# Expert output biases through one transpose and four row tiles; last tiles' gate weights in a product of their own behind the pair table

**Profile.** The page is one execution under the profiler, slowest core; times in us unless marked ns, Lnnn a source line. Parts: engine busy times, 40 slices in busy tenths (PEclk is TensorE's granted clock), DMA queues, the critical chain, the costliest instruction groups (busy, mean ns, idle before and its releaser), DMA issues.

```text
span 1282.9 us, 29679 instructions
## 1 busy us (share of the span) xinstructions
PE 1241.2 (97%) x12214; PEld 709.7 (55%) x12214; DVE 868.7 (68%) x1663; ACT 718.6 (56%) x942; POOL 257.9 (20%) x258
## 2 busy tenths in 40 slices
PE   8989999999999999999999999999999998999998
PEld 5454444555444455544445554444456566877787
DVE  5978888766787967688886768894365685223234
ACT  4557777766677867677776667778433330112120
POOL 3321212211111211111211111202011243122210
PEclk9989999999999999999999999999999997999999
DMA  7833673443365553344663433421020006999993
GB/s 222 133 50 54 87 171 51 73 61 58 58 105 120 80 72 60 51 57 100 127 85 51 56 51 57 73 28 52 8 67 1 2 30 238 394 395 397 390 403 112
DMA packets 49735, 150.17 MB, mean 117 GB/s; under 512 B 16945, under 2 KB 23105, under 8 KB 41665
## 3 DMA queue, kind: packets, MB, share of 16 engines
q1 hardware_dynamic: 45440, 136.68, 45.1%
q0 software_dynamic: 2432, 7.11, 1.8%
q10 hardware_dynamic: 1728, 4.49, 1.0%
HBM read 89.78 MB, written 7.08 MB: 76 GB/s over the span
## 4 chain that ended last, share of the span: by engine, by line
PE 87%; DVE 5%; ACT 4%; issue 2%; POOL 1%; DMA 1%; ACTq 0%; DVEq 0%; POOLq 0%
PE psum L638 21%; PE psum L620 15%; PE psum L598 11%; PE psum L512 7%; PE psum L531 6%; PE psum L1068 5%; PE psum L1096 5%; ACT wts L1158 2%; PE psum L1093 2%; PE psum L1062 2%; PE psum L716 2%; DVE part_max L1398 2%; PE psum L836 1%; PE psum L710 1%; PE psum L666 1%
## 5 line engine op out<-in xcount | busy, mean ns | idle before, releaser
L1408 DVE TENSOR_REDUCE part_max<-psum 128x1 f32<-128x512 f32 x952 | 610.2, 686 | 165.9 <-PE psum L598 164.3
L1158 ACT ACTIVATE wts<-psum 128x1024 f32<-128x1024 f32 x512 | 515.7, 1023 | 93.0 <-PE psum L620 92.2
L638 PE MATMUL psum<-wts,vals 128*17 128x256 f32 x4096 | 317.3, 385 | 0.0
L620 PE MATMUL psum<-queries,keys 51*128 51x256 f32 x2048 | 261.4, 333 | 7.9 <-ACT wts L1158 7.0
L620 PEld LDWEIGHTS psum<-queries,keys 51*128 51x128 f32 x2048 | 158.4, 185 | 199.5 <-issue 141.5
L598 PE MATMUL psum<-keys,queries 51*128 51x512 f32 x1024 | 227.7, 440 | 10.2 <-ACT wts L1158 6.0
L638 PEld LDWEIGHTS psum<-wts,vals 128*17 128x17 f32 x4096 | 69.5, 95 | 120.4 <-issue 96.2
L598 PEld LDWEIGHTS psum<-keys,queries 51*128 51x128 f32 x1024 | 97.1, 184 | 29.5 <-DVE part_max L1398 11.3
L1876 POOL CAST key_high<-key_low 128x1024 fp32r<-128x1024 f32 x31 | 32.1, 1037 | 396.7 <-ACT key_low L1165 392.5
L531 PE MATMUL psum<-wv,ctx_in 64*128 64x256 f32 x768 | 101.4, 394 | 3.1 <-ACT key_low L1165 1.8
L1328 ACT ACTIVATE hid<-psum,b1s 128x128 f32<-128x128 f32 (+1 forms) x124 | 31.6, 350 | 113.4 <-PE psum L1068 77.0
(11 more groups left out here) (256 smaller groups left out, 1028.5 us busy)
## 6 DMA issues: line engine op xcount, KB each, us to landing
keys<-key_high SPq DMA_DIRECT2D x256, 128.0 KB, 4.3
w1s<-in_W SPq DMA_DIRECT2D x31, 1024.0 KB
w2s<-in_W SPq DMA_DIRECT2D x31, 1024.0 KB
keys<-key_low SPq DMA_DIRECT2D x128, 128.0 KB, 6.1
ctx_in<-in_ctxT SPq DMA_DIRECT2D x12, 768.0 KB, 8.7
ctx_in<-in_ctxT ACTq DMA_DIRECT2D x4, 768.0 KB, 12.5
rows_y<-in_zeros SPq DMA_DIRECT2D x1, 2048.0 KB, 8.9
queries<-query_high SPq DMA_DIRECT2D x60, 32.0 KB, 5.0
```

The costliest lines, as they stand in the source:

```text
L620: m = e.matmul(bank(S_BANKS[S_NO["s", n] % 2] + i)[:, hh * SEQ:(hh + 1) * SEQ], keys[64 * i:64 * i + STK, hh, c, at:at + P], queries[g % 3 ...
L638: i = e.matmul(bank(O_BANK)[32 * j:32 * j + VW, 0:SEQ], vals[:, t, h * VW:(h + 1) * VW], wts[n % NW][:, j * SEQ:(j + 1) * SEQ], start=(t = ...
L1158: i = e.activation(wts[n % NW], s_bank(job, 2), ACT.Exp, scale=QSCALE)
L1408: e.reduce_max(part_max[g % 2][:, hq, c:c + 1], bank(M_BANKS[n % 3]), AX_X).then_inc(dve_max, 1)
```

**Starting point.**

| | before |
|---|---|
| time, median of 3 runs | 1286.49 us (1284.54 to 1287.15) |
| profiled execution: own time, span | 1284.67 us, 1282.9 us |
| TensorE busy | 1241.2 us (97%) |
| VectorE, ScalarE, GpSimd busy | 868.7, 718.6, 257.9 us |
| chain that ended last | TensorE 87%, VectorE 5%, ScalarE 4% |
| granted clock of TensorE, 1072 to 1074 us | 1.00 |
| the same, 1074 to 1076, 1076 to 1084 us | 0.61, 0.50 |
| the same, 1088 to 1090, 1090 to 1092 us | 0.53, 0.62 |

**Reference program.**

```python
logits = jnp.einsum('bsd,de->bse', tensor, Wr) + br
probs = jax.nn.softmax(logits, axis=-1)
topv, topi = jax.lax.top_k(probs, NUM_SELECTED)          # 2 of 16
gate = jnp.sum(jax.nn.one_hot(topi, NUM_BANKS) * topv[..., None], axis=-2)
h = jax.nn.relu(jnp.einsum('bsd,edh->bseh', tensor, W1) + b1)   # 256 -> 1024
y = jnp.einsum('bseh,ehm->bsem', h, W2) + b2                    # 1024 -> 256
out = jnp.einsum('bse,bsem->bsm', gate, y)
x = x + out
```

**Modification.** The gates of all eight token groups are turned by one transpose (8 x 16 columns are 128 rows) instead of eight, and copied to SBUF as 128 x 128 instead of 16 x 1024. b2 is laid out by the host so that a product with 32 rows gives the biases of two token groups at once: four products of 32 rows and 512 columns, each on its own rows of the array, instead of eight of 16 rows and 256 columns, and all four now before the pair table. The gate columns of the last two tiles leave the pair table's product and come from sixteen products of 4 columns behind it; GpSimd builds the pair columns first and the gate columns last. VectorE adds the biases before it takes up the gate weights. At the end the second weighing stands before the last tile's result, and the additions of the late rows are placed among the weighings in another order. The fills become 30 before the pair table and 56 behind the gate products, instead of 32.

```diff
--- before.py
+++ after.py
@@ -295,7 +295,7 @@
         xn3 = s3.tile("xn3", (TT, EMB))
         wr = s3.tile("wr", (KE, BANKS))
         br = s3.tile("br", (BANKS,))
-        b2 = s3.tile("b2", (EMB,))
+        b2 = s3.tile("b2", (2 * EMB,))
         bank_no = s3.tile("bank_no", (BANKS,))
         round_up = s3.tile("round_up", (2,))
         place_row = s3.tile("place_row", (1,))
@@ -359,7 +359,7 @@
         s4 = Space(nc, routed)
         gate = s4.tile("gate", (TT, BANKS))
         gtmp = s4.tile("gtmp", (TT, BANKS))
-        gT = s4.tile("gT", (TOK,))
+        gT = s4.tile("gT", (P,))
         filled = s4.tile("filled", (2, BANKS), I32)
         tiles_i = s4.tile("tiles_i", (2, BANKS), I32)
         tiles = s4.tile("tiles", (2, 2 * BANKS))
@@ -451,6 +451,7 @@
             "pe_gT", "act_gT", "pe_b2", "dve_b2", "dve_out", "st_o")
         ld_y = [semaphore(f"ld_y{b}") for b in range(BATCH)]
         st_zero, dve_late, dve_chosen, pe_late = semaphores("st_zero", "dve_late", "dve_chosen", "pe_late")
+        pe_lategate = semaphore("pe_lategate")
 
         def k_landed(f):
 
@@ -999,33 +1000,28 @@
                              start=False, stop=(d == TT - 1))
             i.then_inc(pe_rank, 1)
 
-            def turn_gates(some):
-                e.wait_ge(pool_gate, 1)
-                for i in some:
-                    t = e.matmul(bank(6 + i // 4)[0:BANKS, (i % 4) * P:(i % 4 + 1) * P], gate[:, i], identf,
-                                 start=True, stop=True)
-                return t
-
-            def biases(some):
-                for i in some:
-                    t = e.matmul(bank(B2_BANKS[i // 2])[:, i % 2 * EMB:(i % 2 + 1) * EMB], gT[0:BANKS, i * P:(i + 1) * P],
-                                 b2[0:BANKS], start=True, stop=True)
-                    if i % 2:
-                        t.then_inc(pe_b2, 1)
 
             keep_busy(40, 5)
+            e.wait_ge(pool_gate, 1)
+            e.matmul(bank(6)[:, 0:P], gate.rearrange("p t e -> p (t e)"), identf, start=True, stop=True).then_inc(pe_gT, 1)
             e.wait_ge(dve_owns, 1)
             e.matmul(bank(2)[0:1, 0:len(LOADS)], ownerf, identf[:, 0:len(LOADS)], start=True, stop=True).then_inc(pe_owner, 1)
-            turn_gates(range(TT)).then_inc(pe_gT, 1)
             e.wait_ge(act_gT, 1)
-            biases(range(TT // 2))
+            for i in range(TT // 2):
+                rows = slice(i * 2 * BANKS, (i + 1) * 2 * BANKS)
+                e.matmul(bank(B2_BANKS[i]), gT[rows], b2[rows], start=True, stop=True).then_inc(pe_b2, 1)
+            keep_busy(30, 5)
             for n in range(2 * TT):
-                e.wait_ge(pool_attile, n // TT + 3)
+                e.wait_ge(pool_attile, n // TT + 1)
                 e.wait_ge(dve_atrow, n // TT + 1)
-                i = e.matmul(bank(5)[:, 0:TILES + 2 * LATE], at_row[:, n], at_tile[:, n], start=(n == 0), stop=(n == 2 * TT - 1))
+                i = e.matmul(bank(5)[:, 0:TILES], at_row[:, n], at_tile[:, n, 0:TILES], start=(n == 0), stop=(n == 2 * TT - 1))
             i.then_inc(pe_pair, 1)
-            biases(range(TT // 2, TT))
-            keep_busy(32, 4)
+
+            e.wait_ge(pool_attile, 4)
+            for n in range(2 * TT):
+                i = e.matmul(bank(4)[:, P:P + 2 * LATE], at_row[:, n], at_tile[:, n, TILES:], start=(n == 0), stop=(n == 2 * TT - 1))
+            i.then_inc(pe_lategate, 1)
+            keep_busy(56, 3)
 
 
             def turn(j):
@@ -1308,7 +1304,7 @@
             probs()
 
             e.wait_ge(pe_gT, 1)
-            e.activation(gT[0:BANKS], bank(6, 2)[0:BANKS], ACT.Copy).then_inc(act_gT, 1)
+            e.activation(gT, bank(6)[:, 0:P], ACT.Copy).then_inc(act_gT, 1)
 
 
             for j in range(TILES):
@@ -1766,18 +1762,19 @@
             e.scalar_tensor_tensor(spare, pair, 0.0, spare_no, ALU.is_equal, ALU.mult).then_inc(own.up(), 1)
             e.wait_ge(dve_seq, own.n)
             e.scalar_tensor_tensor(to_row, pair, -1.0, spare, ALU.add, ALU.add).then_inc(dve_to, 1)
-
-            e.tensor_copy(late_parts, bank(5)[:, TILES:TILES + 2 * LATE]).then_inc(own.up(), 1)
+            for i in range(TT // 2):
+                e.wait_ge(pe_b2, i + 1)
+                rows = x[:, 2 * i:2 * i + 2]
+                e.tensor_tensor(rows, bank(B2_BANKS[i]).rearrange("p (t c) -> p t c", t=2), rows, ALU.add).then_inc(dve_b2, 1)
+
             at = [P, LATE, TT]
             e.scalar_tensor_tensor(late_at, second[:, FULL - LATE:FULL].rearrange("p (n o) -> p n o", o=1).broadcast_to(at),
                                    1.0 / TT, eighths.rearrange("p (o i) -> p o i", o=1).broadcast_to(at),
                                    ALU.mult, ALU.subtract).then_inc(dve_late, 1)
+            e.wait_ge(pe_lategate, 1)
+            e.tensor_copy(late_parts, bank(4)[:, P:P + 2 * LATE]).then_inc(own.up(), 1)
             e.wait_ge(dve_seq, own.n)
             e.tensor_tensor(late_gate, late_parts[:, 0:LATE], late_parts[:, LATE:2 * LATE], ALU.add).then_inc(dve_late, 1)
-            for i in range(TT // 2):
-                e.wait_ge(pe_b2, i + 1)
-                rows = x[:, 2 * i:2 * i + 2]
-                e.tensor_tensor(rows, bank(B2_BANKS[i]).rearrange("p (t c) -> p t c", t=2), rows, ALU.add).then_inc(dve_b2, 1)
 
 
             def turned(j):
@@ -1854,16 +1851,18 @@
                     (raw if split(s - 1) else hidden)(s - 1)
                 if s == TILES + 1:
                     weigh(0)
+                    weigh(1)
                 if s >= 2:
                     result(s - 2)
                 if 1 <= s < TILES + 1 and split(s - 1):
                     hidden(s - 1)
                 if 8 <= s < 8 + 4 * LATE:
                     choose((s - 8) // 4, s % 4)
+            weigh(2)
+            late_rows(0)
+            weigh(3)
             for b in range(1, BATCH):
-                weigh(b)
-                late_rows(b - 1)
-            late_rows(BATCH - 1)
+                late_rows(b)
 
 
         @block.gpsimd
@@ -2012,17 +2011,17 @@
             e.tensor_tensor(gate_lo, gates, gate_hi.bitcast(F32), ALU.subtract).then_inc(own.up(), 1)
             e.wait_ge(pool_seq, own.n)
             e.wait_ge(dve_attile, 1)
+            for half in range(2):
+                some = slice(half * TT, half * TT + TT)
+                e.tensor_tensor(at_tile[:, some, 0:TILES], in_tile[:, some],
+                                pair_no[:, some].rearrange("p (n o) -> p n o", o=1).broadcast_to([P, TT, TILES]),
+                                ALU.mult).then_inc(pool_attile, 1)
             at = [P, 2, TT, LATE]
             for part, values in enumerate((gate_hi, gate_lo)):
                 columns = slice(TILES + part * LATE, TILES + (part + 1) * LATE)
                 e.tensor_tensor(at_tile[:, :, columns].rearrange("p (c t) n -> p c t n", c=2),
                                 in_tile[:, :, FULL - LATE:FULL].rearrange("p (c t) n -> p c t n", c=2),
                                 values.bitcast(F32).rearrange("p t (c o) -> p c t o", o=1).broadcast_to(at),
-                                ALU.mult).then_inc(pool_attile, 1)
-            for half in range(2):
-                some = slice(half * TT, half * TT + TT)
-                e.tensor_tensor(at_tile[:, some, 0:TILES], in_tile[:, some],
-                                pair_no[:, some].rearrange("p (n o) -> p n o", o=1).broadcast_to([P, TT, TILES]),
                                 ALU.mult).then_inc(pool_attile, 1)
 
 
@@ -2115,7 +2114,7 @@
                              (bv2, "b_v"), (wo2, "w_out")):
                 e.dma_start(dst, a[src]).then_inc(ld_b, 16)
             e.wait_ge(pe_pv, STEPS)
-            for dst, src in ((wr, "Wr"), (br, "br"), (b2[0:BANKS], "b2"), (bank_no, "bank_no"),
+            for dst, src in ((wr, "Wr"), (br, "br"), (b2, "b2"), (bank_no, "bank_no"),
                              (round_up, "round_up"), (place_row, "place_row"), (place_back, "place_back"), (tile_no, "tile_no"),
                              (row_no, "row_no"), (pair_no, "pair_no"), (spare_no, "spare_no"), (before_f, "before"),
                              (eighths, "eighths")):
@@ -2191,6 +2190,13 @@
     bqkv = i["L0_attn_b_qkv"]
     ctx = i["ctx_768"].transpose(0, 2, 1)
     halves = ctx.reshape(BATCH, CB, 64, NCH // 2, 2, CH).transpose(0, 3, 4, 2, 1, 5)
+    def twofold(v):
+
+        z = np.zeros((P // BANKS // 2, 2, BANKS, 2, EMB), f)
+        z[:, 0, :, 0] = v
+        z[:, 1, :, 1] = v
+        return z.reshape(P, 2 * EMB)
+
     return {
         "x": rows(i["x"].reshape(TOK, EMB), TT),
         "ctxT": np.ascontiguousarray(halves).reshape(BATCH, NCH // 2, P, CB * CH),
@@ -2212,7 +2218,7 @@
         "W1": np.ascontiguousarray(i["L0_ffn_W1"].reshape(BANKS, KE, P, HID).transpose(0, 2, 1, 3)),
         "b1": np.ascontiguousarray(i["L0_ffn_b1"].reshape(BANKS, HC, P).transpose(0, 2, 1)),
         "W2": np.ascontiguousarray(i["L0_ffn_W2"].reshape(BANKS, HC, P, EMB).transpose(0, 2, 1, 3)),
-        "b2": i["L0_ffn_b2"],
```

(1 more changed line is left out.)

**Predicted.** The prediction took the routing chain from at_row masks through pair product, from_row and row gathers to the first up product as the bound. It summed 2.2 + 0.3 = 2.5 us, giving 1284.0 us, between 1281.4 and 1286.8.

**Effect.** Change in run time: -0.33%.

The changed kernel takes 1282.28 us (median of 8 runs, 1280.47 to 1283.53) against 1285.99 us of the kernel before beside it: 3.7 us less, a ratio of 0.9967 with a 95% interval of 0.9955 to 0.9979. Its profiled execution took 1282.02 us with a span of 1280.2 us.

The account below looks back on a forecast made before the run.

Parts of the forecast that it names:

- The pair product ends by 1074.4 to 1074.6 us: Routing stage: with pair columns first, the pair products end near 1074.4 to 1074.6 us, from_row and gathers 2.2 us earlier.
- The second gather takes 7.52 us, unchanged: Ahead of the first up product: the gather still lands in 7.52 us under the weight loads; the shift reaches the end.
- The first up product's slow clock: First up product, 5.20 us at a low clock against 3.57 later: the fill may win some of 1.6 us, or lose it.
- The end gives 0.3 us back: Kernel's end: half of the last addition pair's 1.29 us, less some 0.3 us delay to the last result, gives 0.3 us.
- The other side: Ahead of the pair product: half clock, four wide bias and thirty fill products delay it, about 1288.5 us; slower had 0.06.

**Why the prediction was right in its sign, and too small.**

The changed kernel is 3.7 us faster (0.33%), where 2.5 us were forecast. The main cause that the runs show: GpSimd builds the pair columns ahead of the gate columns, so the row indices (from_row) and with them the gathered rows come earlier, and TensorE has work, gate products and fills, until the rows land. In the changed kernel's trace the first up product starts 1.76 us earlier than before and, at a granted clock of 1.00, is 1.55 us shorter. In the traces with the new order from_row starts 5.5 to 5.9 us behind in_tile (the masks that the columns are built from), in those with the old order 6.9 to 7.4 us. With the order of the columns put back, the gates in the pair product again and the 56 fills as in the change, the kernel took 1286.17 us beside 1285.48 of the kernel before (ratio 1.0001, 0.9986 to 1.0017): nothing of the gain was left.

That does not make the order the whole cause. With the order put back and 80 fills instead of 56 the kernel took 1284.42 us beside 1286.33 (ratio 0.9977, 0.9964 to 0.9991) and kept more than half of the gain by that ratio. With the new order alone put into the kernel before it took 1284.41 us beside 1285.48 (ratio 1.0000, 0.9985 to 1.0015): 2.39 us less from in_tile to the end in the trace, nothing in the time. How the 3.7 us split between the order and the work that fills the wait is not shown.

Point by point:

- *The pair product ends by 1074.4 to 1074.6 us, since the last thing it needs is the second half of at_row; the indices come 2.2 us earlier.* Right in kind, a little too much. Counted from in_tile that end is 4.6 to 4.8 us; measured 5.05, and from_row came 1.87 us earlier. The step missed that GpSimd's pair columns now run beside VectorE's at_row: 2.81 us for the two, against 0.98 behind at_row, each ending 0.36 us after the half of at_row next to it; at_row itself took 2.66 instead of 2.42 us.
  The Trainium skill's page "SBUF — State Buffer", section "Who interferes with whom", says that a VectorE instruction with two SBUF inputs contends with a GpSimd instruction that reads SBUF, and calls the port pair that they share "an exclusive lock"; the trace agrees (2.81 against 0.98 us for the pair columns, 1.11 and 1.24 against 0.26 us for the gate columns).
- *The second gather takes 7.52 us, unchanged, so the first up product shifts by the same 2.2 us, and the shift reaches the end whole.* The sum came near for another reason. The gather took about 6.6 us and landed 2.8 us earlier, but the first up product started only 1.76 us earlier: TensorE was still at its gate products (3.55 us) and 56 fills (6.16 us), at a granted clock of 0.50. With 32 fills in the changed kernel it started 2.44 us earlier. The shift did reach the end whole: behind the first up product the traces differ by the 0.6 us of the end alone.
- *The first up product's slow clock may be won back or lost, and is left out of the sum.* This is the term that was mis-sized: 0 in the sum, 1.55 us in the trace (5.36 to 3.81 us). It moves with the fill. With 32 fills in the changed kernel the first up product took 5.07 us and began 0.68 us sooner, and the median was 0.5 us higher. With 56 fills in the kernel before it took 3.74 us, but it started 0.5 us later and the time (1285.70 against 1286.33 us) can't be told from that of before, at a ratio of 0.9980 to 1.0007. With the new order and 16 fills in the kernel before it took 5.12 us, though TensorE had been at work for all but 0.2 us of the 10 us ahead of it; with the old order and 56 fills in the changed kernel it took 5.78 us. What decides it is not shown.
- *The end gives 0.3 us back.* It gives 0.6: the two weighings in front of the last result took 3.25 us together and ended just behind the last down product, so that the result started 7.22 instead of 7.11 us behind the start of the last down products: 0.11 us of delay, not 0.3. With the old order at the end put back, the stretch behind the first up product grew from 190.0 to 190.8 us.
- *The other side, a half clock and four wide bias products holding the pair table up, for 1288.5 us.* It did not happen: the four products of 32 rows took 1.14 us at a granted clock of 1.00, and the 30 fills 1.85 us; TensorE was idle for 1.57 us when the first pair columns came.

The terms measured in the two traces are 1.76 + 1.55 + 0.61 = 3.92 us, against 3.7 us between the medians. The order and the fill are not additive: with the old order and 80 fills the one trace, with a clock that rose early, had a stretch only 0.08 us longer than the changed kernel's. So how much of the waiting a well-sized fill could have made good without the order stays open. Open too is why the second gather took 6.3 to 7.1 us in the four kernels with the new order and in the one with the old order and 80 fills, and 7.2 to 8.2 us in the three others.

**What to carry to other kernels.**

Order an engine's work by what the next engine on the chain waits for: two small instructions with no reader in a hurry stood between the masks and the indices of every tile. When a wait is shortened, look at the work that was placed to fill it: here gate products and fills now end half a microsecond after the rows land, and the fill also changed the clock of the first product behind it. The longer fill made that product 1.26 us shorter and let it begin 0.68 us later, so it was worth 0.5 us of the stretch, not the 1.55 us by which the product is shorter than before. For a change of a few tenths of a percent, compare stretches from a common event in the traces beside the medians: the start of the stage moved by 6.3 us between executions, for a change of 3.7 us. And take one trace as one execution: with the new order alone the trace was 2.39 us shorter and the time the same.

**What the runs showed of the hardware.**

- TensorE can work without a gap and stay at 1.2 GHz. From 1076 to 1084 us in the changed kernel it was busy for all of the time, with narrow products of full weight tiles and then fills, and the granted clock was 0.50. It had fallen at about 1075.2 us, in the second half of the pair product; in front of the two halves TensorE had been idle for 1.57 and 0.33 us. In the kernel before with the new order alone it was 0.50 from 1077 to 1089 us, through gate products, biases, fills and the first part of the first up product, with TensorE busy for all but 0.2 us.
- A short idle time did not always lower the clock: with 56 fills in the kernel before, 1.59 us of idle in front of the second turn left the granted clock at 1.00 and the first up product at 3.74 us; with the old order and 56 fills, 2.11 and 1.82 us of idle were followed by 0.50 and 5.78 us.
- Four products of 32 rows on their own rows of the array overlap: eight passes of 512 columns (each product takes two) lasted 1.14 us at a granted clock of 1.00. In the same trace sixteen passes of 512 columns over all 128 rows, in the projections of the self-attention, took 7.03 us at the same clock, 0.44 us each; eight of those one after another would be 3.5 us (an estimate from that row).
  The Trainium skill's page "TensorE: Matmul & The Clock Gate", section "Measured speedup vs the span model", gives a measured speedup of 3.07 for four row tiles of 512 columns; 3.5 over 1.14 us is 3.1, so the trace agrees.
